# Moving stores and evacuation traffic of a feed-forward stage to GpSimd's DMA queue, and loading each token tile one tile earlier

### What does this kernel compute?

```python
xn = _layernorm(x, axis=-1)
x = x + _L0_attn_ref(xn, ...) + _L0_ffn_ref(xn, w_gate, w_up, w_down)

# _L0_attn_ref: three 1024x1024 projections g, v, d, then a linear scan over the tokens
x_scan = sigmoid(g) * tanh(v)
a = 0.001 + 0.998 * sigmoid(d)
# _L0_ffn_ref (inner width 4096); activations quantized per token, weights to -1, 0, 1
def _act_quant(x):
    scale = 127.0 / clip(max(abs(x), axis=-1, keepdims=True), 1e-05)
    return clip(round(x * scale), -128.0, 127.0) / scale
gate = silu(_bitlinear(x, w_gate))
up = _bitlinear(x, w_up)
return _bitlinear(gate * up, w_down)
```

### What was edited?

Four kinds of transfer move from SyncE's queue to GpSimd's: the two half stores of pqstage, the loads of scr_acc and the stores of the output in the evacuation. The load of xqF_t for tile i + 1 is issued at the start of tile i instead of at the start of tile i + 1; it waits for the last matmul of tile i - 1, which used the same buffer. The lower half's store is placed after slab 6 instead of slab 4.

```diff
         def b1_store_lo(ti):
             marks = tuple(b1_piece_marks[(ti, pc)] for pc in range(4))
-            op("y", lambda e, i_=pqstage[:, 0:2048], o=scr_pqF[ti][:, 0:2048]:
+            op("g", lambda e, i_=pqstage[:, 0:2048], o=scr_pqF[ti][:, 0:2048]:
                e.dma_start(out=o, in_=i_), sem=SP, inc=16, wait=marks)
...
         def b1_store_hi(ti):
             marks = tuple(b1_piece_marks[(ti, pc)] for pc in range(4, 8))
-            op("y", lambda e, i_=pqstage[:, 2048:4096], o=scr_pqF[ti][:, 2048:4096]:
+            op("g", lambda e, i_=pqstage[:, 2048:4096], o=scr_pqF[ti][:, 2048:4096]:
                e.dma_start(out=o, in_=i_), sem=SP2, inc=16, wait=marks)
...
-                    op("y", lambda e, o=acc_stage[par],
+                    op("g", lambda e, o=acc_stage[par],
                        i_=scr_acc[u * SUP + j * 128:u * SUP + (j + 1) * 128,
                                   h * 512:(h + 1) * 512]:
                        e.dma_start(out=o, in_=i_), sem=LB[par], inc=16,
...
-                    op("y", lambda e, i_=out_stage[par],
+                    op("g", lambda e, i_=out_stage[par],
                        o=d_out[rows:rows + 128, h * 512:(h + 1) * 512]:
                        e.dma_start(out=o, in_=i_[:]), sem=SO[par], inc=16,
                        wait=(acc_rd_mark[par],))
...
+        ld_xq_mark = {}
+
+        def emit_xq_load(ti):
+            xq_wait = [xqT_store[ti]]
+            if ti >= 2:
+                xq_wait.append((T, t_after_tile[ti - 2]))
+            op("y", lambda e, o=xqF_t[ti % 2][:], i_=scr_xqT[ti]:
+               e.dma_start(out=o, in_=i_), sem=LQ[ti % 2], inc=16,
+               wait=tuple(xq_wait))
+            ld_xq_mark[ti] = wv(LQ[ti % 2])
+
         for i in range(NT):
             xqt = xqF_t[i % 2]
-            xq_wait = [xqT_store[i]]
-            if i >= 2:
-                xq_wait.append((T, t_after_tile[i - 2]))
-            op("y", lambda e, o=xqt[:], i_=scr_xqT[i]:
-               e.dma_start(out=o, in_=i_), sem=LQ[i % 2], inc=16,
-               wait=tuple(xq_wait))
-            ld_xq = (wv(LQ[i % 2]),)
+            if i == 0:
+                emit_xq_load(0)
+            if i + 1 < NT:
+                emit_xq_load(i + 1)
+            ld_xq = (ld_xq_mark[i],)
...
-                    if s_ == 4:
+                    if s_ == 6:
                         b1_store_lo(i - 1)
```

### Where does the old version spend its time?

One profiled execution on the slowest core, in us unless ns is written; L12 is line 12 of the kernel. 1 busy time (PEld: TensorE's weight loads), 2 busy tenths in 40 slices (PEclk: granted clock), 3 DMA queues, 4 the chain that ended last, 5 costly groups with the idle time before them and its releaser, 6 DMA issues.

```text
span 7793.6 us, 44719 instructions; the slowest of 8 cores (7727.6 to 7793.6 us)
## 1 busy us (share of the span) xinstructions
PE 2148.9 (28%) x9367; PEld 1010.7 (13%) x9490; DVE 2802.8 (36%) x4901; ACT 397.3 (5%) x676; POOL 610.9 (8%) x481
## 2 busy tenths in 40 slices
PE   0112222222100000000000055555555555555553
PEld 0012221122100000000000022122221222121211
DVE  2334333343411131113211164444444444444442
ACT  1101110011000000000000000000000000000000
POOL 0000000000011101110111010001111010001010
PEclk9966666666555555555555577777777777777777
DMA  3111111111311131113121313333333333333334
GB/s 84 51 43 37 40 42 34 43 38 40 106 47 47 44 115 48 47 45 100 54 57 47 110 49 86 86 83 84 85 87 85 85 83 85 87 84 89 81 84 120
DMA packets 693290, 538.14 MB, mean 69 GB/s; under 512 B 532208, under 2 KB 532240, under 8 KB 690976
## 3 DMA queue, kind: packets, MB, share of 16 engines
q1 hardware_dynamic: 689408, 528.91, 24.2%
q0 software_dynamic: 3616, 6.38, 0.5%
HBM read 356.60 MB, written 109.05 MB: 60 GB/s over the span
## 4 chain that ended last, share of the span: by engine, by line
SPq 29%; DVE 23%; DMA 20%; PE 13%; issue 7%; POOL 4%; ACT 3%; DVEq 1%; ACTq 0%; POOLq 0%
SPq L576 12%; SPq L289 11%; PE pb L819 4%; PE pb L815 4%; DMA pqs<-scr_pqF 4%; POOL pqstage L275 3%; PE pb L734 2%; DVE qg L529 2%; DMA pbuf<-wdown 2%; DMA pbuf<-wup 2%; DMA pbuf<-wgate 2%; SPq L414 2%; DVE x_grp L272 2%; PE pb L462 2%; DVE x_grp L270 2%
## 5 line engine op out<-in xcount | busy, mean ns | idle before, releaser
L819 PE MATMUL pb<-wqu,xqF_t 128*128 128x512 bf16 x2048 | 920.8, 450 | 782.3 <-DMA xqF_t<-scr_xqT 764.9
L815 PE MATMUL pb<-wqg,xqF_t 128*128 128x512 bf16 x1968 | 900.4, 458 | 590.6 <-DMA xqF_t<-scr_xqT 506.2
L734 PE MATMUL pb<-wdr,pqs 128*128 128x512 bf16 x2005 | 605.1, 431 | 974.9 <-DMA pqs<-scr_pqF 965.3
L462 PE MATMUL pb<-wqu,wqg 128*128 128x256 bf16 x3072 | 385.9, 287 | 1467.1 <-DMA wqu<-scr_xn 1467.1
L268 DVE TENSOR_SCALAR qt<-pbuf,wsc 128x512 f32<-128x512 f32 x192 | 97.9, 510 | 1565.3 <-DMA pbuf<-wdown 527.2
L839 DVE SCALAR_TENSOR_TENSOR pbuf<-pb,dvecs,epi 128x512 f32<-128x512 f32 x256 | 192.1, 751 | 1279.4 <-ACT epi L829 1273.5
L275 POOL TENSOR_TENSOR pqstage<-x_grp 128x512 bf16<-128x512 f32 x192 | 264.2, 1376 | 4135.1 <-DVE x_grp L272 4135.1
L462 PEld LDWEIGHTS pb<-wqu,wqg 128*128 128x128 bf16 x3072 | 309.7, 103 | 1520.3 <-issue 1470.5
L501 PE MATMUL pb<-scal,ones_sb 128*1 128x1 f32 x6 | 0.6, 163 | 1683.2 <-DVE scal L532 1683.2
L815 PEld LDWEIGHTS pb<-wqg,xqF_t 128*128 128x128 bf16 x2048 | 236.6, 116 | 1742.4 <-issue 1594.0
L734 PEld LDWEIGHTS pb<-wdr,pqs 128*128 128x128 bf16 x2048 | 194.9, 103 | 1302.1 <-issue 1142.9
(11 more groups left out here) (87 smaller groups left out, 2063.9 us busy)
## 6 DMA issues: line engine op xcount, KB each, us to landing
wdr<-scr_wdT SPq DMA_DIRECT2D x512, 256.0 KB, 3.1
pbuf<-wdown SPq DMA_DIRECT2D x64, 512.0 KB, 4.2
pbuf<-wgate SPq DMA_DIRECT2D x64, 512.0 KB, 3.9
pbuf<-wup SPq DMA_DIRECT2D x64, 512.0 KB, 4.0
scr_pqF<-pqstage SPq DMA_DIRECT2D x64, 512.0 KB, 3.2
pqs<-scr_pqF SPq DMA_DIRECT2D x1024, 32.0 KB, 2.7
pbuf<-x SPq DMA_DIRECT2D x32, 512.0 KB, 3.4
x_grp<-x SPq DMA_DIRECT2D x32, 512.0 KB, 5.0
```

The costliest lines, as they stand in the source:

```text
L462: e.matmul(o, l, r, start=st, stop=sp),
L734: e.matmul(o, l, r, start=st, stop=sp),
L815: e.matmul(o, l, r, start=st, stop=sp),
L819: e.matmul(o, l, r, start=st, stop=sp),
```

### How fast was the old version?

| | |
|---|---|
| median of 3 runs | 7790.51 us (7789.7 to 7809.05) |
| profiled execution | 7795.54 us |
| span of its slowest core | 7793.6 us |
| mean granted TensorE clock, share of full speed | 0.660 to 0.662 on all cores |
| busy share of the span | PE 28%, DVE 36%, ACT 5%, POOL 8% |
| busy between 5000 and 7600 us, tenths of a 195 us slice | PE 5, DVE 4 |
| HBM traffic | 60 GB/s mean |

### What was expected?

The path was taken as the feed-forward slab loop through VectorE, SyncE and TensorE; 17 us won less 3 leaves 14 per pair, 15 pairs and a bit, about 205, lowered to 190: 7,600 us, between 7,535 and 7,700.

### Faster or slower?

New time over old: 0.980, so faster.

The kernel after takes 7642.81 us in the median of 8 runs (7617.48 to 7657.22), before 7795.44 us; the ratio is 0.980 with an interval of 0.9782 to 0.9814. The forecast was 7,600 in a range of 7,535 to 7,700.

A forecast was written before the change was run, and what follows sets the result against it.

The forecast's parts named there:

- early load of xqF_t: Feed-forward tile boundaries: prefetching xqF_t saves VectorE's wait, 8.3 us without evacuation plus 5.6 with it, per pair of tiles.
- half stores to GpSimd: The lower half's store leaves SyncE after the transposes: 1.5 us saved per tile, 3.0 per pair.
- evacuation to GpSimd: The serial load, add, store chain moves to GpSimd's slower queue: costs about 3 us per pair of tiles.
- what VectorE stood for the first slab: Measure of the prefetch's gain at a tile boundary: 8.34 us without evacuation, 5.64 us with it.
- my term was 48: The lower half store's 1.5 us per tile, taken over the whole kernel: 48 us.
- 8 x 0.2 + 4 x 0.4: Evacuation on GpSimd: 0.53 us per issue against 0.34, some half microsecond more per load; about 3 us per pair.
- Discount: About 205 us over 15 pairs and a bit, lowered to 190 because won time meets other waits of the loop.
- The warned-of way to a slower kernel: GpSimd's queue 3 us slower per evacuation transfer, eight of them: 7 us lost per pair, about 7,895 us; slower 0.08.

### Why was the prediction right in its direction and a little too high in its gain?

The forecast was 190 us less; 153 were measured. The main cause of the gain, as far as the parts were measured apart, is the earlier load of xqF_t. With that load alone, and all transfers on SyncE, the kernel took 0.978 of the time of the kernel before, which can't be told from the whole change (0.980); with the moves to GpSimd's queue alone it took 0.988. The half stores' move alone was not measured and may be worth as much as the early load. What kept the whole change from more is the evacuation on GpSimd's queue: with the early load and the two half stores moved, but the evacuation left on SyncE, the kernel took 7520.2 us, 0.964.

The forecast added up three terms per pair of tiles, one with an evacuation and one without. The measured column is from the mean times of such tiles in the profiled executions, with the parts put in one after the other, in this order:

| us per pair of tiles | forecast | measured |
|---|---|---|
| early load of xqF_t | 14 | 10.4 |
| half stores to GpSimd | 3 | 8.5 |
| evacuation to GpSimd | -3 | -8.1 |
| together | 14 | 10.8 |

So the mechanisms and their signs were right, and the sizes were not: the last two terms were both too small by a factor of almost three, in opposite directions. That the total came within 43 us is in good part luck. In another order the terms come out otherwise: on top of the moves the early load is worth 4.1 us per pair.

- **The early load: 8.3 us forecast for a tile without evacuation and 5.6 for one with it; alone it gave 5.9 (93.6 to 87.7) and 4.5 (111.5 to 107.0).** The measure was what VectorE stood for the first slab, and not what TensorE stood for xqF_t (11.2 us at such a boundary, of which VectorE's row maximum and its first pieces covered some). It was the better measure, but an upper bound: in the mean this wait was 7.2 and 6.1 us, it went to 0.1, and other waits took 1.3 and 1.6 us of it back. The tile without evacuation became 8.5 us shorter in the whole change, close to the 8.3, but 2.9 of these came from the half stores, and with their term the forecast for this tile was 9.8.
- **The half stores: 1.5 us per tile forecast.** Added to the early load they brought the time from 0.978 to 0.964, 1.4% or about 106 us where my term was 48. I had counted the lower store alone. The upper one waits in the same way: with all transfers on SyncE the transposes were issued by 6189.23 and the upper store only at 6190.46. Twice 1.5 is the 2.9 us of the tile without evacuation. In the other tile they gave 5.6, also because the upper store stood ahead of the evacuation's first load: with the store gone from that queue VectorE's wait for this load fell from 5.3 to 2.9 us in the mean.
- **The evacuation: 3 us per pair forecast for GpSimd's slower queue, about 8 measured.** With the early load's 3.6 us it is what made the gain smaller than forecast. Tiles with evacuation take 101.4 us with it on SyncE and 109.2 with it on GpSimd, everything else alike, and from the row maximum's start to the last add it is 22.9 against 31.1 us. The term "8 x 0.2 + 4 x 0.4" was about right for the chain itself: the evacuation is four quarters of load, add and store, and from one add to the next it takes 5.5 us on GpSimd instead of 4.5, three times over. It left out the first load, which stands behind the upper store that I had moved into the same queue: VectorE waited 8.2 us for it against 2.9. It was issued 2.1 us later, and landed 6.1 us after its issue instead of 2.9, beside the store's own transfer and the loads that SyncE, now free, issues at that time; which of these slows it was not isolated. With the half stores kept on SyncE and the evacuation on GpSimd, the stretch was 25.4 us.
- **The end of the kernel.** From the last row maximum to the end it became 10 us longer (182.5 to 192.5); the last two evacuations lie there. In the three kernels with the evacuation on GpSimd this stretch took 192.2 to 194.9 us, in the three with it on SyncE 182.5 to 185.8. I had left this out.
- **Discount.** The sum was given as 205 us (14 x 15 is 210) and I took 15 off for other waits. Without the evacuation's move the other terms, 17 us per pair, make about 255 us; the kernel without it won 3.6% or about 280. That does not show that the loop takes nothing back: the early load gave 10.4 of its 14 us, and the half stores, worth more than priced, covered it.

The warned-of way to a slower kernel, 3 us more for each of the eight evacuation transfers, did not come: 24 us per pair against the measured 8.

The parts don't add up. On top of the early load, the stores' move is worth 1.4% when the evacuation is on SyncE and nothing that can be told when it is on GpSimd (0.977 without, 0.980 with it). The evacuation's move costs 1.6% with the stores beside it and nothing that can be told without them (0.978 and 0.977). Either one alone on GpSimd separates the waiting store from the chained loads; both there put them back into one line, and on the slower queue.

### What carries over to other kernels?

When transfers are moved off a queue that issues in order, write down what each stands behind in the new queue and what that waits for. A store that waits for something to land, moved together with a chain of load, add, store, takes its wait along. Price such a chain by its period from one add to the next on either queue, and add the wait of its first load for what stands ahead of it. Look too at what the freed queue will issue in the same microseconds: here the one load of the chain that met those transfers took about twice as long to land as the others. An early load is worth at most what the engine on the path stood for at that boundary, here about three quarters of it, and not the whole wait of the engine that reads it.

### What did the runs show of the hardware?

- A transfer issued from GpSimd after a VectorE add starts later and costs more. After the change the add that ended at 6191.23 was followed by the store's issue at 6191.80, the load's at 6192.33 and the next add at 6195.60. With the evacuation on SyncE the add ended at 6109.26, the store was issued at 6109.34, the load at 6109.78, and the next add came at 6112.73. From load issue to add it is 3.27 against 2.95 us (medians of the last three loads of an evacuation 3.54 and 3.21). "DMA: Bandwidth & Descriptors" of the Trainium skill (section Specifications) gives about 1 us to the first byte on GpSimd's path and 0.6 on SyncE's. By that rule, as an estimate, the load alone would be 0.4 us later; the trace agrees (0.3), and shows another 0.58 us before the load is issued.
- After idling, TensorE ran at its lower level for some us, so idle time cost something once more. In the kernel before, after 27.3 us of idling at an evacuation, the matmuls took 0.63 us each from 6087.3 to 6091.1 (granted clock 0.50, the level of 1.2 GHz) and then 0.38 us (granted clock 1.00, 2.4 GHz). After 11.2 us of idling they took 0.63 us from 6181.2 to 6186.6, and in the kernel after, after 23.5 us, until about 6211.6. The mean granted clock of the slowest core rose from 0.661 to 0.668 with the change, and to 0.673 where the evacuation stayed on SyncE.

```profile
6087.30 0.58 PE L815 MATMUL pb<-wqg,xqF_t 128*128 128x512 bf16 x1 [27.33 <-DMA xqF_t<-scr_xqT]
6087.68 0.63 PE L819 MATMUL pb<-wqu,xqF_t 128*128 128x512 bf16 x1
...
6091.36 0.38 PE L815 MATMUL pb<-wqg,xqF_t 128*128 128x512 bf16 x1
```
